# The V tile of a deformable convolution is loaded patch by patch instead of block row by block row

**Profiler page.** One profiled execution on the slowest core, in us unless ns is written; L12 is line 12 of the kernel. 1 busy time (PEld: TensorE's weight loads), 2 busy tenths in 40 slices (PEclk: granted clock), 3 DMA queues, 4 the chain that ended last, 5 costly groups with the idle time before them and its releaser, 6 DMA issues. The chain is left out here.

```text
span 4938.4 us, 94984 instructions
## 1 busy us (share of the span) xinstructions
PE 3926.6 (80%) x33202; PEld 3267.4 (66%) x33202; DVE 2771.8 (56%) x5709; ACT 2161.3 (44%) x3576; POOL 1307.7 (26%) x1237
## 2 busy tenths in 40 slices
PE   7898899887457777777677769999999999996233
PEld 5666666664345555555666759999999999995222
DVE  1799999999623333333566665555555555553222
ACT  2355555554312222222222246666666666664222
POOL 0254555555501111111355510000000000002565
PEclk7999999998667777777555579999999999998555
DMA  4566666663188888888444443434444343443777
GB/s 123 150 180 181 185 186 193 179 183 125 63 185 206 197 197 198 197 197 198 127 139 138 144 146 135 157 133 150 142 141 152 134 158 133 148 145 130 241 245 241
DMA packets 536915, 815.05 MB, mean 165 GB/s; under 512 B 44729, under 2 KB 392518, under 8 KB 531110
## 3 DMA queue, kind: packets, MB, share of 16 engines
q1 hardware_dynamic: 437222, 518.21, 37.7%
q0 software_dynamic: 54000, 171.49, 10.3%
q10 hardware_dynamic: 45408, 121.58, 8.2%
HBM read 491.39 MB, written 319.75 MB: 164 GB/s over the span
## 5 line engine op out<-in xcount | busy, mean ns | idle before, releaser
L1567 DVE TENSOR_TENSOR h_split<-HM,h_split 128x512 fp32r<-128x512 f32 x568 | 386.8, 692 | 481.5 <-ACT h_split L1532 481.5
L1470 PE MATMUL psY<-w_split,h_split 128*128 128x256 f32 x2272 | 633.6, 279 | 0.0
L1471 PE MATMUL psY<-w_split,h_split 128*128 128x256 f32 x2272 | 627.6, 276 | 0.0
L1472 PE MATMUL psY<-w_split,h_split 128*128 128x256 f32 x2272 | 627.3, 276 | 0.0
L1550 ACT ACTIVATE HM<-psH,b_sb 128x512 f32<-128x512 f32 x568 | 391.4, 689 | 532.7 <-PE psH L1472 532.7
L458 DVE SCALAR_TENSOR_TENSOR psF<-XL,dw_sb,psF 128x512 f32<-128x512 f32 x768 | 547.0, 748 | 16.1 <-PE psF L420 15.3
L1457 POOL DMA_DIRECT2D ye<-Y x71 | 54.1, 762 | 1564.5 <-DVE Y L1594 1519.7
L1470 PE MATMUL psH<-x_split,w_split 128*128 128x512 f32 x1136 | 441.8, 389 | 8.6 <-DVE w_split L1567 8.6
L1472 PE MATMUL psH<-x_split,w_split 128*128 128x512 f32 x1136 | 447.9, 394 | 0.0
L1471 PE MATMUL psH<-x_split,w_split 128*128 128x512 f32 x1136 | 446.0, 393 | 0.0
L809 PE MATMUL psD<-A,V 120*32 120x48 f32 (+1 forms) x11264 | 231.0, 244 | 256.7 <-issue 212.5
(11 more groups left out here) (177 smaller groups left out, 8081.6 us busy)
## 6 DMA issues: line engine op xcount, KB each, us to landing
w_sb<-in_w SPq DMA_DIRECT2D x142, 1024.0 KB, 8.0
V<-v_blk SPq DMA_DIRECT2D x88, 960.0 KB, 15.7
taps_t<-KB SPq DMA_DIRECT2D x128, 384.0 KB, 3.5
xe<-zero ACTq DMA_DIRECT2D x40, 1024.0 KB
p_XR<-xe SPq DMA_DIRECT2D x71, 512.0 KB, 4.2
ye<-Y POOLq DMA_DIRECT2D x71, 512.0 KB, 4.4
X<-in_x SPq DMA_DIRECT2D x64, 512.0 KB, 5.3
XC<-x SPq DMA_DIRECT2D x64, 512.0 KB, 4.1
```

Source lines behind the costliest of these rows:

```text
L1470: nc.tensor.matmul(out, a[0], b[0], start=start, stop=False)
L1471: nc.tensor.matmul(out, a[0], b[1], start=False, stop=False)
L1472: return nc.tensor.matmul(out, a[1], b[0], start=False, stop=stop)
L1567: return nc.vector.tensor_tensor(part, whole, high, ALU.subtract)
```

**Timings so far.**

| | before |
|---|---|
| median of 3 | 4941.02 us (4934.43 to 4947.3) |
| profiled execution, its own time | 4940.0 us |
| its span | 4938.4 us |
| busy share of the span: PE, PEld, VectorE, ScalarE, GpSimd | 80%, 66%, 56%, 44%, 26% |
| DMA, mean over the span | 165 GB/s |
| `V` loads | 88 of 960.0 KB each, median 15.7 us from issue to landing |

**Reference program.**

```python
v = (xh @ vp_w.T + vp_b).reshape(n, h, w, c)          # n=8, h=w=64, c=256
# offset, mask: from a depthwise 3x3 convolution and a projection
acc = corner(y0, x0, wy0*wx0) + corner(y0, x1, wy0*wx1) \
    + corner(y1, x0, wy1*wx0) + corner(y1, x1, wy1*wx1)   # reads v near each pixel
out = einsum('nglpc,nglp->nglc', acc, m)
out = out.reshape(n, L, c) @ op_w.T + op_b             # then x + out
```

**Modification.** The one load for each block row, which covered eight patches on 120 partitions with runs of 1 KB from eight places a partition, becomes eight loads, one for each patch. The source of each is one contiguous stretch of 120 KB of `v_blk`, and it goes to 1 KB on each of 120 partitions. The semaphore counts are multiplied by the eight loads (`NBX` is 8).

```diff
-        V_IMG = [16 * sum(len(strips[s]) for s in range(k, NS, 2)) for k in range(2)]
+        V_IMG = [16 * NBX * sum(len(strips[s]) for s in range(k, NS, 2)) for k in range(2)]
...
             def load_values(n, s):
                 for i, by in enumerate(strips[s]):
-                    corner = v_blk[n, by, 0, 0, 0:1]
-                    src = bass.AP(corner.tensor, corner.offset, [[C, Q], [BW * RH * C, NBX], [1, C]])
-                    sp.dma_start(V[:, s % 2, NBX * i:NBX * (i + 1)], src).then_inc(v_in[s % 2], 16)
+                    for bx in range(NBX):
+                        patch = v_blk[n, by, BW * bx:BW * bx + RW].rearrange("x r c -> (x r) c")
+                        sp.dma_start(V[:, s % 2, NBX * i + bx], patch).then_inc(v_in[s % 2], 16)
...
-                    pe.wait_ge(v_in[s % 2], n * V_IMG[s % 2] + 16 * sum(len(strips[k]) for k in range(s % 2, s + 1, 2)))
+                    pe.wait_ge(v_in[s % 2], n * V_IMG[s % 2] + 16 * NBX * sum(len(strips[k]) for k in range(s % 2, s + 1, 2)))
```

**After the run.** New time over old: 0.9761, so faster.

The kernel after took 4822.68 us (median of four, 4815.81 to 4825.8), the kernel before 4938.66 us beside it: a ratio of 0.9761, 95% interval 0.9743 to 0.9779. The change makes it faster by 2.4%.

A forecast was written before the change was run, and what follows sets the result against it. The prediction took TensorE to bound the sampling stage, where the change acts. From 4941 us it added 10 us for longer instruction-fetch gaps and took off 5 us for faster packets: 4946 us, range 4875 to 5035 us.

The forecast's parts named there:

- likeliest case of no change: Whole kernel: time stays within 0.3%, forecast 4946 us; chance 0.40.
- No larger packets, so contiguous sources save little.: V's queue, sampling stage: a partition still takes 1 KB, so packets stay about 1 KB at 79 ns; contiguous sources save little.
- The bytes stay, so `V`'s DMA time is off TensorE's path.: Sampling stage: bytes unchanged, 29.8 us strips cover V loads of 15.7 us median, 28.2 us at most; added DMA off TensorE's path.
- an "if": Sampling stage: if "issue" gaps are instruction fetches sharing DMA engines, they grow about a twentieth, some 10 us on the path.
- The way to faster: Sampling stage: adjacent reads shorten packets, a quarter of the "issue" gaps goes, about 4890 us; chance of faster 0.28.
- What is added: V loads: 24 issues a strip on SyncE, 10 us inside 29.8; 112 more completion writes a block row, 49 us DMA time.
- The way to slower: V loads: at 1.5 us each, 24 take 36 us a strip, TensorE waits at 32 strips, about 5140 us; chance of slower 0.32.

**Why the prediction was wrong.**

The prediction gave 4946 us (4875 to 5035) and a likeliest case of no change; the kernel took 4822.68 us, 2.4% less than before.

**Main cause.** `V`'s 1 KB packets became shorter, 59.7 ns for 80.6, because of the order in which a load writes its 120 partitions; beside `V`'s traffic TensorE then stood still less after its instruction packets. In the sampling stage this took 84.6 us off the idle time that "issue" ended ahead of the `psD` matmuls (212.5 to 127.9), 76 us off all of TensorE's idle time (some other waits grew), and 41 us off the same 14,992 matmuls at a granted clock of 0.76 instead of 0.72. The 76 and the 41 us together are the 117 us by which the stage became shorter.

**"No larger packets, so contiguous sources save little."** Both halves hold; what the sum made of them does not. With one load onto 120 partitions and near instead of far sources the kernel took 4921.47 us, nearly the time before; with eight loads of one run to each partition and sources 80 KB apart it took 4822.88 us, the time after. The failed step is the price: 79 ns was taken as what a packet of 1 KB costs whatever the load, and the same bytes written in another order took 59.7 ns. The recorded packets already hinted at that, before any change: 10% of them took 46 ns or less, half of them 81 ns or more. A mean far above the fastest packets of its size is a question to ask.

**"The bytes stay, so `V`'s DMA time is off TensorE's path."** The double buffer did cover `V`; TensorE waited for it 16.3 us once, as before (18.5). But `V`'s traffic reaches TensorE another way. All 68 gaps over 0.3 us inside runs of `psD` matmuls end about 1.45 us after a 16 KB packet of instructions; 43 of them, 97.9 us, fell while `V` was loading, and 18, 26.6 us, do so now. With an eighth of `V`'s bytes 3 remain, 2.5 us, and the kernel took 4735.28 us. The prediction named this as an "if". The step that failed is the size it was given, 10 us of loss against 5 us of gain from faster packets, where 84.6 us of gain were measured; the row of 182 us of "issue" in 800 us was in front of it, and was not followed to its packets.

**"A quarter of the issue gaps goes, about 4890 us."** The way to faster had the right path and was too small: 84.6 of 212.5 us went, two fifths. It had the wrong reason for the shorter packets, adjacent reads: with sources 2 KB apart the kernel still took 4804.86 us. And the clock was left out, though a granted 0.72 in a stage of many short stops was worth a look. With less idle time went a higher mean of the granted clock: 0.72 in the stage of 984 us, 0.76 in that of 867, 0.79 in that of 781 with an eighth of `V`'s bytes. With it the same matmuls became 41 us shorter, which no term of the sum held.

**What is added.** For the seven more loads a block row the prediction charged 24 issues a strip on SyncE, which would fit, and 16 completion writes a load, off TensorE's path. Neither was on the path: the issues cost 330 ns each at the median, not 421, and held up nothing; the packets of 4 bytes on q1, taken for the completion writes and bounded at 79 ns, take 12.6 ns each, and there are 15 a load, not 16 (704 x 15 = 10,560). The kernel before has 15 a load too (88 x 15 = 1320); with 128 partitions there are 16 (1407 recorded for 88 loads).

**The way to slower** (loads that cost 1.5 us each, so that `V` comes late) did not come about: the 1.5 us was the author's supposition, no run shows it, and a load took 330 ns to issue. With eight loads of every eighth partition, at 870 ns an issue, it did in part: TensorE waited 130.6 us for `V`.

**Why the order of the writes matters.** Shown: it is neither the source, nor the number of loads by itself (eight loads of 15 neighbouring positions: 101.9 ns a packet, 4992.38 us), nor eight runs in a row to a partition by themselves (one load of 128 partitions: 55.7 ns, 4820.16 us). Where the partitions of a load lie closer together, its packets took longer: 15 neighbours 101.9 ns, 15 that lie 8 apart 76.0 ns (114.7 and 84.7 where 16 or more packets were in flight). Not shown, since no record tells which engine writes which partition, is the mechanism. Open too is where a fetch waits: only its packet is recorded, and that takes as long as before (1.18 us for 1.16).

**What to carry to other kernels.**

Here every gap inside a run of matmuls without waits followed an instruction packet. Lay such gaps beside the 16 KB packets, and see whether they recur at the same matmuls in every turn of a loop; if they fall where other traffic flows, as 97.9 of the 167.5 us did here, that traffic can be on the path however early its data lands. Compare the mean duration of a DMA's packets with the fastest of the same size: here half took 81 ns or more and a tenth 46 ns or less, and another shape on the SBUF side won more than half of that back. For a tile of 120 partitions with several runs to each, try loads that write one run to each partition, or a load of 128 partitions: they gained 2.4% and 2.3% here, the second with an eighth of the loads. The run with 128 partitions shifted the values of each image's last block row; a kernel that keeps it has to avoid that, say with room for eight more positions behind the last slab, which was not run.

**What the runs showed of the hardware.**

- Packets of 1 KB to SBUF took 55.7 to 101.9 ns on the mean, by the place and order of their writes; with one run to each of 120 partitions, sources 1, 2 or 80 KB apart differed by 1.3 ns at most (59.7, 59.2 and 60.5).
- In the kernel before, TensorE stopped 68 times inside runs of matmuls, 2.5 us on the mean, after instruction packets, though the body of the loop is one straight run of instructions; of these 167.5 us, 68.7 us remain with an eighth of `V`'s bytes.
- A load onto partitions that lie 8 apart took SyncE 870 ns to issue, one onto neighbouring partitions 329 ns.
